# A four-layer decoder: order of attention scores, routing of expert results, and state-space vector work

## What was changed

In attention, the next group's first scores stand ahead of the last turn and of the value projections; values and, in layer 2, keys and queries come one place earlier. In the sparse phases the rows sent carry one more number, the place in token order to which the result belongs; GpSimd copies these out of each block and scatters the block's results there, and plain transfers of 1 MB fetch them. Each sparse phase has its own region buffer, cleared with a ramp of numbers, and the result buffer's token part is cleared too. In layer 0 the second pick is sent while the blocks of the first are computed. In the state-space phase one product makes both halves of a state, and the scaling of the layer norm goes to ScalarE. In the dense experts the second tile of the next group is done at the end of the group before. The output is stored in four parts.

```diff
# attention, TensorE
                 for u in range(units):
                     if u + ahead < units:
                         scores(u + ahead)
...
+                    if front and u == units - 1:
+                        values(u - 2, at, late)
+                        scores(0, True)
                     if u >= 1:
                         turn(u - 1, at, late)
...
                         project_values(a, front.at, 0)
                         project_values(a, front.at, 1)
                 if front:
-                    scores(0)
                     if ph == L2X:
-                        scores(1)
+                        scores(1, True)
# attention, ScalarE
                         spread_keys(a, front)
-                        if ph != L1X:
-                            v_hold(a, front, 0)
                     if u >= 1:
                         turned(u - 1, at, late)
...
+                    if front and u == units - 1 and ph != L1X:
+                        v_hold(a, front, 0)
# sparse, start of the program
             for r in range(REGIONS):
-                sp.dma_start(d["moe_x"][r * CAP:(r + 1) * CAP, :], d["zeros"]).then_inc(moe_cleared, 16)
+                for ph in SPARSE:
+                    sp.dma_start(d[f"moe_x{ph}"][r * CAP:(r + 1) * CAP, :], d["blank"][r * CAP:(r + 1) * CAP, :])\
+                        .then_inc(moe_cleared, 16)
+                sp.dma_start(d["moe_y"][REGIONS * CAP + r * 1024:REGIONS * CAP + (r + 1) * 1024, :],
+                             d["blank"][0:1024, 0:P]).then_inc(moe_cleared, 16)
# sparse, the queue of plain DMAs
+                    def fetch(k, c):
+                        first = REGIONS * CAP + k * TOKENS + c * CHUNK * P
+                        sp.dma_start(fetched_at(ph, k)[:, c * CHUNK:(c + 1) * CHUNK, :],
+                                     d["moe_y"][first:first + CHUNK * P, :].rearrange("(t p) f -> p t f", p=P))\
+                            .then_inc(M[f"moe_got{k}{c}"][0], 16)
...
                         if j >= 2:
                             sp.wait_ge(*at("moe_xturned", own + j - 1))
+                            sp.wait_ge(*at("moe_ids", j - 1))
...
-                        store(j - 4)
# sparse, GpSimd
+                def take_ids(j):
+                    eng.wait_ge(*at(f"moe_landed{j % 2}", 16 * (j // 2 + 1)))
+                    n = jobs[own + j].n // P
+                    eng.tensor_copy(block_ids[:, j, 0:n], block_rows[j % 2][:, 0:n, P]).then_inc(M["moe_ids"][0], 1)
+
+                def send_results(j):
+                    eng.wait_ge(*at("moe_ids", j + 1))
+                    eng.wait_ge(*at("moe_y", own + j + 1))
+                    for t in range(jobs[own + j].n // P):
                         eng.indirect_dma_start(
-                            tokens_all[:, t, :], None, d["moe_y"][0:REGIONS * CAP // (2 if half else 1), :],
-                            bass.IndirectOffsetOnAxis(get_from[k][:, t:t + 1], 0))\
-                            .then_inc(M[f"moe_got{t // TILES}"][0], 16)
+                            d["moe_y"], bass.IndirectOffsetOnAxis(block_ids[:, j, t:t + 1], 0),
+                            block_y[j % 2][:, t * P:(t + 1) * P], None).then_inc(M[f"moe_stored{j % 2}"][0], 16)
...
+                for j in range(len(BLOCKS)):
+                    take_ids(j)
+                    if ph == L0F:
+                        send(1, range(3 * j, min(3 * j + 3, ALL_TILES)))
+                    if j >= 1:
+                        send_results(j - 1)
+                send_results(len(BLOCKS) - 1)
# state space, VectorE
-                        for t in range(TILES):
-                            ins = TS(res[:, t, :], res[:, t, :], res_mv[:, t, 0:1], res_rstd[:, t:t + 1],
-                                     ALU.subtract, ALU.mult)
-                        ins.then_inc(S["res_scaled"].sem, 1)
+                        STT(res_shift[:, :], res_mv[:, :, 0], -1.0, res_rstd[:, :], ALU.mult, ALU.mult)\
+                            .then_inc(S["res_moved"].sem, 1)
...
-                    TT(db[s % 3], wk(6 + h), banks[:, MAMBA_B + st % 2, :], ALU.mult)\
+                    halves = lambda ap: ap.rearrange("p (h n) -> p h n", h=2)
+                    TT(halves(db[st % 2]), halves(wk(6, 2)), times(banks[:, MAMBA_B + st % 2, :], 2), ALU.mult)\
                         .then_inc(S["db_ready"].sem, 1)
# state space, ScalarE
+                    for t in (2 * half, 2 * half + 1):
+                        ins = eng.activation(res[:, t, :], res[:, t, :], ACT.Identity,
+                                             bias=res_shift[:, t:t + 1], scale=res_rstd[:, t:t + 1])
# dense experts, VectorE (ScalarE likewise)
                     hidden(0, front.at)
+                    eng.wait_ge(*at("down_done", tiles))
+                    hidden(1, front.at)
                 add_out(i, at)
```

## The computation

```python
x = x + L0_attn(ln(x));  x = x + L0_xattn(ctx, ln(x), mask);  x = x + L0_moe(ln(x))
x = x + L1_mamba(ln(x)); x = x + L1_xattn(ctx, ln(x), mask);  x = x + L1_moe(ln(x))
x = x + L2_linear(ln(x)); x = x + L2_xattn(ln(x), ctx);       x = x + L2_moe(ln(x))
x = x + L3_attn(ln(x));  x = x + L3_depool(ln(x), ctx, lens); x = x + L3_moe(ln(x))

# L0_moe and L3_moe: two experts a token, each expert takes its first 1280 tokens of a pick
disp = zeros(E, C, D).at[eid, pos].add(where(valid, x, 0))
eo = einsum(silu(disp @ w_gate) * (disp @ w_up), w_down)
out += where(valid, weight * eo[eid, pos], 0)
# L1_mamba: h = exp(dt*A) * h + dt * B * u over time, y = sum_n h*C, then a layer norm of residual + y @ W_out
# attention: softmax(q @ k.T + mask) @ v by head
```

## Where the time went without the edit

| What | Value |
|---|---|
| Median of 3 runs | 7620.98 us (7619.99 to 7622.12) |
| Profiled execution, its span | 7623.55 us, 7621.7 us |
| Busy PE, DVE, ACT, POOL | 70%, 60%, 36%, 27% |
| Mean granted TensorE clock | 0.814 |
| Idle of VectorE ahead of the maximum over scores (512 calls, plain attention phases of layers 0, 2 and 3) | 467.5 us |
| DMA rate in the first 100 us | 288 GB/s |
| Store of the output, 4,096 KB, from issue to landing | 15.9 us |
| Clearing of the regions, 16 transfers of 640 KB, from issue to landing | median 39.4 us |

### One profiled run, no edit

How to read it: one execution, slowest core, us unless ns; L and a number is a source line. 1 busy time by engine, 2 the same in 40 slices (tenths; PEclk the granted TensorE clock), 3 DMA queues, 4 the chain that set the end, 5 groups by cost and what they waited for, 6 DMA issues and landing times.

```text
span 7621.7 us, 101014 instructions
## 1 busy us (share of the span) xinstructions
PE 5371.3 (70%) x32744; PEld 2924.6 (38%) x32744; DVE 4592.5 (60%) x9829; ACT 2710.1 (36%) x4311; POOL 2030.7 (27%) x1592
## 2 busy tenths in 40 slices
PE   3676666399377777755677777777799977665690
PEld 2444444255122222223333754444444434443240
DVE  4655455233499999987655666767566656665232
ACT  1433332133255555543332124444333334411230
POOL 1221111512455555532100002323100012212406
PEclk9887776699698989975688778888899978866895
DMA  4000000112000000011000000000000000020122
GB/s 152 0 0 19 24 25 10 56 55 64 25 0 0 0 0 0 0 26 35 18 0 0 0 7 9 11 8 10 2 0 0 0 28 0 0 66 15 61 76 70
DMA packets 196819, 166.10 MB, mean 22 GB/s; under 512 B 33018, under 2 KB 181323, under 8 KB 195925
## 3 DMA queue, kind: packets, MB, share of 16 engines
q1 hardware_dynamic: 180308, 130.92, 5.8%
q0 software_dynamic: 16384, 33.59, 1.6%
HBM read 122.47 MB, written 52.46 MB: 23 GB/s over the span
## 4 chain that ended last, share of the span: by engine, by line
issue 45%; PE 25%; POOL 13%; DVE 12%; DMA 2%; ACT 2%; DVEq 0%; POOLq 0%; SPq 0%; ACTq 0%
POOL work L629 4%; DVE work L2186 4%; PE banks L1673 3%; PE banks L1662 3%; PE banks L1665 3%; PE banks L1380 3%; PE banks L1365 3%; POOL moe_x L706 2%; PE banks L1347 2%; PE banks L1108 2%; POOL work L674 2%; PE banks L1460 1%; PE banks L1522 1%; POOL sel L629 1%; POOL work L718 1%
## 5 line engine op out<-in xcount | busy, mean ns | idle before, releaser
L674 POOL TENSOR_TENSOR work<-work 128x512 f32<-128x512 f32 x512 | 713.1, 1394 | 557.3 <-DVE work L2186 495.0
L1522 PE MATMUL banks<-work,squares 128*128 128x512 f32 x1024 | 632.2, 712 | 252.6 <-POOL work L674 250.8
L1859 DVE TENSOR_REDUCE att_small<-banks 128x8 f32<-128x512 f32 (+1 forms) x512 | 347.4, 679 | 467.5 <-PE banks L1204 467.5
L2398 DVE TENSOR_TENSOR sel<-sel,banks 128x512 f32<-128x512 f32 (+1 forms) x320 | 193.7, 606 | 701.1 <-PE banks L1665 665.6
L635 POOL TENSOR_TENSOR rstd<-vare,power 128x4 f32<-128x4 f32 x144 | 145.1, 1008 | 1693.7 <-DVE vare L1772 1689.1
L629 POOL TENSOR_TENSOR work<-work,att_small 128x1024 f32<-128x1024 f32 (+1 forms) x224 | 344.1, 1536 | 935.1 <-DVE att_small L1873 935.1
L820 ACT ACTIVATE work<-banks 128x1024 f32<-128x1024 f32 (+1 forms) x320 | 273.2, 854 | 711.9 <-PE banks L1216 711.5
L1026 ACT ACTIVATE banks<-work,l1w 128x512 f32<-128x512 f32 x512 | 350.7, 689 | 379.7 <-DVE work L2186 376.6
L1216 PE MATMUL banks<-squares,work 128*128 128x128 f32 x1408 | 260.3, 336 | 290.5 <-POOL work L629 290.3
L2186 DVE TENSOR_TENSOR_SCAN work<-banks,work 128x512 f32<-128x512 f32 x336 | 407.6, 1213 | 46.9 <-issue 46.1
L1522 PEld LDWEIGHTS banks<-work,squares 128*128 128x128 f32 x1024 | 175.8, 207 | 639.3 <-POOL work L674 609.0
(11 more groups left out here) (357 smaller groups left out, 12377.4 us busy)
## 6 DMA issues: line engine op xcount, KB each, us to landing
work<-in_ctx SPq DMA_DIRECT2D x32, 512.0 KB, 3.8
work<-moe_x SPq DMA_DIRECT2D x64, 256.0 KB, 2.9
moe_y<-work SPq DMA_DIRECT2D x64, 256.0 KB, 2.3
moe_x<-in_zeros SPq DMA_DIRECT2D x16, 640.0 KB, 39.4
sel<-in_ctx SPq DMA_DIRECT2D x32, 256.0 KB, 4.0
big<-in_ffn_l SPq DMA_DIRECT2D x1, 6144.0 KB, 21.1
big<-in_ffn_l SPq DMA_DIRECT2D x1, 5168.0 KB, 15.1
work<-in_mask_f SPq DMA_DIRECT2D x16, 256.0 KB, 3.1
```

The source lines that it names most:

```text
L674: eng.tensor_tensor(wk(16 + s % 2), wk(14 + s % 2), wk(18 + s // 2 % 2), ALU.mult)\
L1522: ins = mm(banks[:, MAMBA_Y + h, :], ident, wk(16 + h), start=n == 0, stop=n == D_STATE - 1)
L1859: link(eng.tensor_reduce(mh, raw, AXX, ALU.max))
```

## A guess before measuring

No engine is full (PE 70% busy); waits bind the stages. The terms, 7621 - 320 - 185 + 15 - 40 + 57, give 7148 us; overlapping waits make the point 7180 us, range 7070 to 7320.

## Timing with the edit

Run time went down by 5.7%.

The changed kernel takes 7183.96 us (7173.45 to 7193.36, 4 runs) beside 7620.48 us of the kernel before: a ratio of 0.9427, 95% interval 0.9415 to 0.9438.

What follows compares the result with a forecast made beforehand.

Steps and rivals of the forecast that it cites:

- Attention, forecast 320 us off: Five attention phases: scores placed first save 300 us in four phases and some 20 in the fifth.
- the 5 us at each boundary of four phases: Attention group boundaries: scores first save 5 us at each of 15 boundaries in four phases, 300 us.
- about 2 us for the second unit's scores: Attention boundaries: the second unit's scores, now behind the projections, give back about 2 us of the gain.
- the cross-attention of layer 1, put at 20 us: Cross-attention of layer 1: without projections ahead of its scores, the new order saves only some 20 us.
- Sparse phases, forecast 185 off and 15 back: Sparse phases: scatters among blocks and 1 MB fetches save 125 and 60 us; blocks waiting for GpSimd cost 15.
- the 15 us given back in both sparse phases: Sparse block stages: blocks waiting for GpSimd give back 15 us of the saving.
- the 125 forecast: End of the last sparse phase: fetch and adds replace 128 gathers behind the last block, 125 us off.
- the way to a slower kernel: Sparse blocks: scatters and id copy delay 96 block loads by 3 us (+290), attention's gain lost; about 7740 us, chance 0.04.
- Start, forecast 57 us later: Program start: clearing grows from 10.5 to 29.5 MB ahead of VectorE's small plug transfer, 57 us later.
- State space, forecast 30 off: State-space phase: VectorE leaves out a 2.04 us scaling per group, joint product about level; 30 us off.
- Dense experts, forecast 10 off: Dense experts: their edit saves 10 us.
- overlapping waits: Step from the sum of 7148 us to the point: overlapping waits make 7180 us likelier.

Runs made afterwards that it cites:

- the scores in the middle: Changed kernel with the next group's first scores behind the last turn and values but ahead of the value projections; 7434.74 us, one run.

## Review

### Why the total was right and its terms were not

**Main cause.** Of the 437 us, some 380 come from one edit: TensorE now makes the next group's first attention scores ahead of the last turn and of the value projections, so that VectorE hardly stands at a group boundary any more. The whole change with only these scores put back took 7566.3 us, where the whole change takes 7184.0, 382 us less. The attention edits alone took the kernel from 7624.0 to 7258.4 us. In the traces VectorE's idle time ahead of the maximum over scores is 467.5 us before, 132.0 after, and 463.3 with the scores put back. The other parts of the change together are worth 58 us (7624.0 to 7566.3, with the scores put back) to 74 us (7258.4 to 7184.0, beside the attention edits).

**Attention, forecast 320 us off, measured 377 by the phases' lengths and 366 by the edits alone.** The mechanism was right, and the size was taken too low in two terms.

The first is the 5 us at each boundary of four phases. The forecast let VectorE resume near 420 us in place of 427.12, with the keys ready at 418.82, and took off about 2 us for the second unit's scores, which now stand behind the projections. The 2 us were right (1.7 on average in layer 0). But VectorE, idle for 9.7 us at a boundary of plain attention (layers 0 and 3) before, now resumes 0.3 us after it is done, for the keys come earlier too: ready 1.0 us before VectorE is done, where they were ready 1.5 us after. The change lets ScalarE spread them before the last unit's exponential, and the forecast left that out. With the scores put back, the earlier keys alone gained nothing. What the scores' new place gives without them no run shows; an estimate from these rows is that with keys as late as before VectorE would resume 2.5 us later at each of the 30 boundaries of plain attention, some 75 of the 382 us. The period of a group in the middle of a phase fell by 6.3 us in plain attention of layer 0 (35.85 to 29.55), 7.0 in that of layer 3, 5.7 in the cross-attention of layer 2, and only 2.6 in that of layer 0.

The second is the cross-attention of layer 1, put at 20 us because it has no projections; it gave 48.5. That priced what else stood ahead of its scores, the turn with its wait and the values, too low. With the scores ahead of the projections but behind the turn and the values, that phase gained nothing (398.2 us), plain attention kept some 30 us of 92 to 102, and the kernel took 7434.7 us in a single run: of the 382 us, the projections make 132, and the turn, the values and the wait together 251. At a boundary of that run TensorE stood 5.03 us ahead of the turn for GpSimd's probabilities; the keys were ready 3.2 us before the turn began, and turn and values then took 2.9. The Trainium skill, "TensorE: Matmul & The Clock Gate", section "Architectural detail", says that TensorE's queue can pull weight loads ahead of running products, while ScalarE and VectorE take their work strictly in order. At this boundary nothing was pulled ahead across the wait: the scores' first weight load stands at 469.52 us and their first product at 469.53, both behind the turn that began at 466.61.

**Sparse phases, forecast 185 off and 15 back, measured 125 off (53.5 in layer 0, 60.8 in layer 3, 10.8 in the last store).** The failed step was the 15 us given back in both sparse phases. The end of the last phase, its store included, shrank from 181 to 49.6 us, 131 instead of the 125 forecast, and the sparse phase of layer 0 by 53.5 against 60. But the block stage of the last phase grew from 283 to 340 us. In it GpSimd copies the places out of a block only after the scatters of an earlier block, and the load that reuses the buffer waits for the copy; TensorE then waited for a load in 15 places, 26.5 us, and its granted clock fell from 0.99 to 0.91 of 2.4 GHz, so that the same products kept it busy 24 us longer. With the copy one block earlier the stage took 288 us at a clock of 0.98, and the kernel 47 us less. The forecast had named this chain, as the way to a slower kernel, and priced the likeliest case as if it had slack. The same page of the Trainium skill, section "HAM oscillation", tells of a kernel whose waits for DMAs, some 3 to 5 us each between shorter pieces of work, send the clock down. Here the longest of the 15 waits was 2.0 us, and the clock fell all the same: 0.91 with these waits, 0.98 without them.

**Start, forecast 57 us later, measured 65.** VectorE's wait for the small plug transfer grew from 26.42 to 91.74 us. The reason was right: 29.5 MB of clearing in place of 10.5 MB stand ahead of it. With the attention edits alone, and so the old clearing, VectorE waited 25.8 us. Where the plug waits is new: before, it was issued at 56.1 us and landed 30.0 us later; now SyncE, which issues the plain DMAs, comes to it only at 142.2 us, behind the issues of the clearing, and it lands 8.9 us later.

**State space, forecast 30 off, measured 17.** A group's period fell by 1.3 us (80.94 to 79.63, mean of 13 groups), less than the 2.04 us of scaling that left VectorE. Over some 14 groups VectorE's idle time ahead of its scans grew from 45.0 to 66.7 us, 1.5 us for each group, and 59.3 us of it now end with ScalarE, which got the scaling. That the scaling makes these waits is likely, but no run took it back. The joint product takes 1.11 us from its start to the next instruction beside two of 0.58 to 0.60, so it was about level, as forecast.

**Dense experts, forecast 10 off, measured 10 longer.** Layer 1's phase went from 436.7 to 448.3 us, layer 2's from 719.5 to 717.6. The time to the first group's addition in layer 1 is 48.7 us in both traces with the old dense program and 53.8 to 54.3 in all four with the new one, so some 5 us of the 12 are the edit's. The rest also shows in the trace with the attention edits alone (442.2 us in all); why stays open.

**The step from the sum to the point.** The sum was 7148 us, and 32 us were added for "overlapping waits", which rested on no row. That the result fell on 7184 is luck: in the traces attention was 57 us better than forecast, sparse 45 worse, dense 20, state space 13 and start 8 worse, and the added 32 us happened to cover what was left. The four runs of the changed kernel, from 7173 to 7193 us, are themselves further apart than the 4 us of the miss.

### What to carry to other kernels

In an in-order stream, ask of each instruction what it waits for, and put the one that feeds the stalled engine ahead of one that still has to wait, even if that one is short: here the turn and the values with the wait between them and the ready keys were worth 251 us, the value projections 132. When an engine off the critical path gets a second duty, follow the cycle that hands a buffer back, and put the small step that releases it ahead of the bulk work. A total that fits says little; compare phase by phase.

### What was not expected of the hardware

The cross-attention of layer 0 ran the same instructions in 552.7 us in the changed kernel and in 515.6 us in the kernel with the attention edits alone. In 460 and 450 us of it the granted clock was 0.73 and 0.81, and TensorE was busy for 333.5 and 313.2 us:

```profile
690.00:1150.00 460.00, 333.51 (x3395) 237.90 (x3395) 255.26 (x699) 175.01 (x361) 71.70 (x69) 0.73 0.09 27
```

```profile
630.00:1080.00 450.00, 313.20 (x3588) 225.33 (x3588) 267.57 (x729) 183.29 (x380) 75.89 (x73) 0.81 0.09 28
```

What tips this phase to either clock stays open, and so does how much of the 37 us between the two lengths is the clock's: with the scores in the middle the phase took 551.3 us at 0.78 (over 450 us of it). The changed kernel's own four runs lie at 7173, 7176, 7192 and 7193 us, with mean granted clocks of 0.832, 0.833, 0.825 and 0.829, and no trace here tells why.
